# Layer-1 input of a fused GNN kernel: node rows turned to columns by vector-engine block transposes and a DRAM table instead of TensorE transposes

### Which function is being tuned?

```python
h = jnp.maximum(_layernorm(x, axis=-1), 0.0)
# _gnn_ref(h):
h = feature + segment_sum(feature[src], dst, N)       # 50000 x 128
h = jnp.maximum(h @ w1 + b1, 0.0) @ w2 + b2           # 128 -> 512 -> 512
h = jax.nn.elu(h)
h2 = h + segment_sum(h[src], dst, N)                  # 50000 x 512
out = jnp.maximum(h2 @ w3 + b3, 0.0) @ w4 + b4        # 512 -> 512 -> 128
x = x + out
```

### Which lines change?

TensorE's four transposes of each tile's layer-1 input are taken out. `flip_h` on VectorE transposes blocks of 32 x 32 of `agg_in` into `h0`, in chunk 0 of step i for tile i+2; SyncE stores `h0` in four DMAs into `hT_table`, which exchanges the blocks between the partition groups, and loads it back into the new tile `hT`. `upper_hT` and `low_hT` read `hT` through a permuted access pattern instead of bank HB, and stay in chunk 2. ScalarE's next write to `h0` waits for the store. `transpose_out` waits for the edge sum that used bank HB before it.

```diff
--- before.py
+++ after.py
@@ -53,6 +53,7 @@
     W = H + D
     own_table = nc.dram_tensor("own_table", [(TE2 + 1) * P, W], F32).ap()
     key_rows = nc.dram_tensor("key_rows", [TE4 * P], F32).ap()
+    hT_table = nc.dram_tensor("hT_table", [2 * P, ROWS], F32).ap()
     win_rows = nc.dram_tensor("win_rows", [TE4 * P], F32).ap()
 
     ctx = ExitStack()
@@ -83,6 +84,7 @@
         x_in = sb("x_in", [P, 2, SUB * D])
         agg_in = sb("agg_in", [P, 2, SUB * D])
         h0 = sb("h0", [P, 2, SUB * D])
+        hT = sb("hT", [P, ROWS])
         hT_hi = sb("hT_hi", [P, 2, ROWS], F32R)
         hT_lo = sb("hT_lo", [P, 2, ROWS], F32R)
         a1_hi = sb("a1_hi", [P, 2, KC, ROWS], F32R)
@@ -193,7 +195,9 @@
         out_stored = [sem(f"out_stored{q}") for q in range(2)]
         n_stat, var_ready, root_ready, nmr_ready = sem("n_stat"), sem("var_ready"), sem("root_ready"), sem("nmr_ready")
         h0_ready, h1_ready = sem("h0_ready"), sem("h1_ready")
-        hT_ps, hT_hi_ready, hT_lo_ready = sem("hT_ps"), sem("hT_hi_ready"), sem("hT_lo_ready")
+        h_flipped, hT_hi_ready, hT_lo_ready = sem("h_flipped"), sem("hT_hi_ready"), sem("hT_lo_ready")
+        hT_stored = [sem(f"hT_stored{q}") for q in range(2)]
+        hT_loaded = [sem(f"hT_loaded{q}") for q in range(2)]
         l1_ps, r1_ready, a1_hi_ready, a1_lo_ready = sem("l1_ps"), sem("r1_ready"), sem("a1_hi_ready"), sem("a1_lo_ready")
         l2_ps, pre2_ready, min2_ready, ex2_ready = sem("l2_ps"), sem("pre2_ready"), sem("min2_ready"), sem("ex2_ready")
         h2_ready, h2_hi_ready, h2_lo_ready = sem("h2_ready"), sem("h2_hi_ready"), sem("h2_lo_ready")
@@ -229,6 +233,14 @@
         def by_chunk(columns):
 
             return columns.rearrange("p (k f a) -> p f k a", f=4, k=KC)
+
+        def permuted(columns):
+
+            return columns.rearrange("p (a j c) -> p j a c", a=4, j=SUB)
+
+        def by_row(columns):
+
+            return columns.rearrange("p (j a c) -> p j a c", a=4, j=SUB)
 
         def apart(engine):
 
@@ -624,12 +636,27 @@
 
             def load_agg(n, q):
 
-                wait(sp, hT_ps, n - 1)
+                wait(sp, h_flipped, n - 1)
 
                 o = min(n + LAG, TE2 - 1) if isinstance(n, int) else n + LAG
                 odd = o % 2 if isinstance(n, int) else q
                 sp.wait_ge(scattered[odd], filled(o, odd))
                 sp.dma_start(agg_in[:, q, :], node_rows(agg_table, n)).then_inc(agg_loaded[q], 16)
+
+            def store_h(n, q):
+
+                sp.wait_ge(h_flipped, n + 1)
+                wait(sp, hT_loaded[q], filled(n, q) - 16)
+                rows = hT_table[q * P:(q + 1) * P, :].rearrange("(b i) c -> i b c", b=4)
+                for a in range(4):
+                    sp.dma_start(rows[:, :, a * P:(a + 1) * P],
+                                 h0[a * Q:(a + 1) * Q, q, :].rearrange("i (b c) -> i b c", b=4))\
+                      .then_inc(hT_stored[q], 16)
+
+            def load_hT(n, q):
+                sp.wait_ge(hT_stored[q], 4 * filled(n, q))
+                wait(sp, hT_lo_ready, n)
+                sp.dma_start(hT[:, :], hT_table[q * P:(q + 1) * P, :]).then_inc(hT_loaded[q], 16)
 
             def store_z(n, q):
                 sp.wait_ge(z_flipped, KC * (n + 1))
@@ -662,12 +689,16 @@
                 edge_part(sp, general_case, zero_and_load, i + E0 + 4, q)
                 if exists(i - 2):
                     store_z(i - 2, q)
+                if exists(i + 2):
+                    store_h(i + 2, q)
                 if exists(i + 4) and not (isinstance(i, int) and i + 4 < 2):
                     load_x(i + 4, q)
                 if exists(i - 2):
                     load_res(i - 2, q)
                 if exists(i + 3):
                     load_agg(i + 3, 1 - q)
+                if exists(i + 2):
+                    load_hT(i + 2, q)
                 if exists(i - 2):
                     store_out(i - 2, q)
                 own_part(sp, general_case, own_store, i - 6, q)
@@ -891,7 +922,7 @@
             def norm(n, q, half):
 
                 act.wait_ge(nmr_ready, n + 1)
-                wait(act, h1_ready, n - 1)
+                wait(act, hT_stored[q], 4 * filled(n, q) - 64)
                 for j in (2 * half, 2 * half + 1):
                     last = act.activation(h0[:, q, j * D:(j + 1) * D], x_in[:, q, j * D:(j + 1) * D], ACT.Relu,
                                           bias=nmr[:, q, j:j + 1], scale=rstd[:, q, j:j + 1])
@@ -899,9 +930,9 @@
                     last.then_inc(h0_ready, 1)
 
             def upper_hT(n, q):
-                act.wait_ge(hT_ps, n + 1)
+                act.wait_ge(hT_loaded[q], filled(n, q))
                 wait(act, l1_ps, KC * (n - 1))
-                act.activation(hT_hi[:, q, :], HB[:, :], ACT.Copy).then_inc(hT_hi_ready, 1)
+                act.activation(by_row(hT_hi[:, q, :]), permuted(hT[:, :]), ACT.Copy).then_inc(hT_hi_ready, 1)
 
             def relu_1(n, c):
                 act.wait_ge(l1_ps, KC * n + c + 1)
@@ -1145,9 +1176,16 @@
                 dve.scalar_tensor_tensor(nmr[:, q, :], mv[:, q, :, 0], -1.0, rstd[:, q, :], ALU.mult, ALU.mult)\
                    .then_inc(nmr_ready, 1)
 
+            def flip_h(n, q):
+
+                dve.wait_ge(h1_ready, n + 1)
+                dve.transpose(h0[:, q, :].rearrange("p (b j a) -> p b j a", b=4, j=SUB),
+                              agg_in[:, q, :].rearrange("p (j b a) -> p b j a", b=4, j=SUB)).then_inc(h_flipped, 1)
+
             def low_hT(n, q):
                 dve.wait_ge(hT_hi_ready, n + 1)
-                dve.tensor_tensor(hT_lo[:, q, :], HB[:, :], hT_hi[:, q, :].bitcast(F32), ALU.subtract)\
+                dve.tensor_tensor(by_row(hT_lo[:, q, :]), permuted(hT[:, :]), by_row(hT_hi[:, q, :].bitcast(F32)),
+                                  ALU.subtract)\
                    .then_inc(hT_lo_ready, 1)
 
             def low_1(n, c, q):
@@ -1200,6 +1238,8 @@
                         flip_z(n, k, q if c == 0 else 1 - q)
                     if c == 0 and exists(i + 3):
                         norm(i + 3, 1 - q)
+                    if c == 0 and exists(i + 2):
+                        flip_h(i + 2, q)
                     if c == 1:
                         edge_part(dve, general_case, edge_stats, o, 1 - q)
                         own_part(dve, general_case, own_add, i - 6, q)
@@ -1272,15 +1312,6 @@
             pe.transpose(X[3][:, 0:NB], b_nat[:, :], ident[0:NB, 0:NB]).then_inc(bias_tr, 1)
             general_case = edges_all(pe, nothing, edge_step)
 
-            def transpose_in(n, q):
-                pe.wait_ge(h1_ready, n + 1)
-                wait(pe, out_ready, n - 4)
-                edge = min(n + E0, TE2 - 1) if isinstance(n, int) else n + E0
-                pe.wait_ge(e_sum_ready, edge + 1)
-                for j in range(SUB):
-                    last = pe.transpose(HB[:, j * P:(j + 1) * P], agg_in[:, q, j * D:(j + 1) * D], ident[:, :])
-                last.then_inc(hT_ps, 1)
-
             def layer1(n, c, q):
                 pe.wait_ge(hT_lo_ready, n + 1)
                 if not isinstance(n, int) or n > 0:
@@ -1317,9 +1348,9 @@
                                      start=(k == 0 and m == 0), stop=(k == KC - 1 and m == 2))
                 last.then_inc(l4_ps, 1)
 
-            def transpose_out(n, last_hT):
+            def transpose_out(n):
                 pe.wait_ge(oT_ready, n + 1)
-                pe.wait_ge(hT_lo_ready, last_hT)
+                pe.wait_ge(e_sum_ready, min(n + E0 + 5, TE2) if isinstance(n, int) else n + E0 + 5)
                 for s in range(SUB):
                     last = pe.transpose(HB[:, s * P:(s + 1) * P], oT[:, s * P:(s + 1) * P], ident[:, :])
                 last.then_inc(o_ps, 1)
@@ -1343,10 +1374,8 @@
                     n, k = behind(i, c)
                     if exists(n):
                         layer4(n, k)
-                    if c == 1 and exists(i + 2):
-                        transpose_in(i + 2, q)
                     if c == 2 and exists(i - 2):
-                        transpose_out(i - 2, i + 3 if exists(i + 2) else T)
+                        transpose_out(i - 2)
                     if c == 3:
                         newest = min(i, T + 1) - 2 if isinstance(i, int) else i - 2
                         edge_part(pe, general_case, edge_product(newest), i + E0 + 3, 1 - q)
```

### What does the profiler show before the change?

The page is one execution under the profiler, slowest core; times in us unless marked ns, Lnnn a source line. Parts: engine busy times, 40 slices in busy tenths (PEclk is TensorE's granted clock), DMA queues, the critical chain, the costliest instruction groups (busy, mean ns, idle before and its releaser), DMA issues.

```text
span 3192.6 us, 54796 instructions
## 1 busy us (share of the span) xinstructions
PE 3089.7 (97%) x14711; PEld 2567.1 (80%) x14711; DVE 2010.9 (63%) x4460; ACT 2145.7 (67%) x3830; POOL 1454.2 (46%) x1294
## 2 busy tenths in 40 slices
PE   2899999999999999999999999999999999996998
PEld 2788888888888888888888888888888888885998
DVE  4556666666666666666666666666666666655997
ACT  3677777777777777777777777777777777653443
POOL 4334444444444444444444444444444444324776
PEclk9999999999999999999999999999999999998999
DMA  4234433344334443344333443334433333327896
GB/s 142 48 87 117 121 104 106 112 121 120 99 104 119 121 117 98 107 121 121 111 101 110 121 121 105 103 113 121 120 100 104 110 112 107 81 82 239 267 265 192
DMA packets 389766, 388.76 MB, mean 122 GB/s; under 512 B 31434, under 2 KB 283360, under 8 KB 389690
## 3 DMA queue, kind: packets, MB, share of 16 engines
q1 hardware_dynamic: 347076, 305.95, 31.9%
q0 software_dynamic: 39200, 76.39, 9.6%
q10 hardware_dynamic: 3414, 5.58, 0.5%
HBM read 189.31 MB, written 199.20 MB: 122 GB/s over the span
## 4 chain that ended last, share of the span: by engine, by line
PE 95%; issue 1%; DMA 1%; POOL 1%; ACTq 0%; ACT 0%; SPq 0%; DVE 0%; POOLq 0%; DVEq 0%
PE bank L1307 33%; PE bank L1297 33%; PE bank L1239 12%; PE bank L1316 8%; PE bank L556 3%; PE bank L546 1%; PE bank L1281 1%; PE bank L1324 1%; DMA own<-in_x,dst_all 0%; PE bank L1267 0%; DMA agg_table<-e_sum,rep_all 0%; DMA own_table<-own 0%; ACTq L829 0%; DMA nat_i<-in_src 0%; PE bank L1266 0%
## 5 line engine op out<-in xcount | busy, mean ns | idle before, releaser
L784 POOL TENSOR_TENSOR h_lo<-h,h_hi 128x512 fp32r<-128x512 f32 x392 | 506.4, 1292 | 1493.8 <-ACT h_hi L927 1493.8
L1297 PE MATMUL bank<-a_hi,w_lo 128*128 128x512 f32 x1568 | 617.5, 394 | 0.0
L1297 PE MATMUL bank<-a_hi,w_hi 128*128 128x512 f32 x1568 | 616.3, 393 | 0.7 <-DVE h L1169 0.7
L1307 PE MATMUL bank<-h_hi,w_lo 128*128 128x512 f32 x1568 | 616.0, 393 | 0.0
L1307 PE MATMUL bank<-h_hi,w_hi 128*128 128x512 f32 x1568 | 613.5, 391 | 0.0
L1297 PE MATMUL bank<-a_lo,w_hi 128*128 128x512 f32 x1568 | 613.1, 391 | 0.0
L1307 PE MATMUL bank<-h_lo,w_hi 128*128 128x512 f32 x1568 | 611.4, 390 | 0.0
L922 ACT ACTIVATE ex<-ex 128x512 f32<-128x512 f32 x392 | 247.8, 632 | 337.6 <-DVE ex L1162 337.6
L927 ACT ACTIVATE h_hi<-h 128x512 fp32r<-128x512 f32 x392 | 247.8, 632 | 298.9 <-DVE h L1169 298.9
L1162 DVE TENSOR_SCALAR ex<-bank 128x512 f32<-128x512 f32 x392 | 270.3, 689 | 212.0 <-ACT bank L917 211.4
L1169 DVE SCALAR_TENSOR_TENSOR h<-ex,bank 128x512 f32<-128x512 f32 x392 | 268.9, 686 | 207.1 <-ACT ex L922 206.2
(11 more groups left out here) (159 smaller groups left out, 5607.1 us busy)
## 6 DMA issues: line engine op xcount, KB each, us to landing
z_table<-z_out SPq DMA_DIRECT2D x392, 256.0 KB, 5.0
own_table<-own SPq DMA_DIRECT2D x98, 320.0 KB, 2.2
x_in<-in_x SPq DMA_DIRECT2D x98, 256.0 KB, 5.3
agg_in<-agg_table SPq DMA_DIRECT2D x98, 256.0 KB, 3.6
x_res<-in_x SPq DMA_DIRECT2D x98, 256.0 KB, 4.4
out<-x_res SPq DMA_DIRECT2D x98, 256.0 KB, 2.1
z_out<-own_table SPq DMA_DIRECT2D x98, 256.0 KB
agg_table<-zeros SPq DMA_DIRECT2D x88, 256.0 KB
```

The costliest lines, as they stand in the source:

```text
L784: pool.tensor_tensor(h2_lo[:, q, c, :], h2[:, c % 2, :], h2_hi[:, q, c, :].bitcast(F32), ALU.subtract)\
L1297: last = pe.matmul(Y[c % 2][:, :], W[2][a][:, k * H + c * P:k * H + (c + 1) * P], A1[b][:, q, k, :], start=(k == 0 and m == 0), stop=(k == ...
L1307: last = pe.matmul(Z[c % 2][:, :], W[3][a][:, k * H + c * P:k * H + (c + 1) * P], H2[b][:, q, k, :], start=(k == 0 and m == 0), stop=(k == ...
```

### How fast was the old version?

| | before |
|---|---|
| median of 3 runs | 3189.68 us |
| the profiled execution's own time | 3194.36 us |
| its span | 3192.6 us |
| TensorE (PE) busy | 3089.7 us (97%) |
| VectorE (DVE) busy | 2010.9 us (63%) |
| ScalarE (ACT) busy | 2145.7 us (67%) |
| GpSimd (POOL) busy | 1454.2 us (46%) |
| PE's share of the chain that ended last | 95% |
| granted TensorE clock, mean | 0.992 |
| DMA, mean over the span | 122 GB/s |

### What happened to the run time?

Run time went up by 8.5%.

The changed kernel took 3463.01 us (median of 4 runs, 3457.48 to 3464.45), the kernel before 3190.72 us beside it; the ratio is 1.085 (95% interval 1.0837 to 1.0864).

The account below looks back on a forecast made before the run. TensorE bounds the kernel before at about 28.6 us a step; the ScalarE, VectorE and GpSimd loop then sets about 31.7 us, 3.9 - 0.8 = 3.1 us longer. Over about 90 steps that is 280 us: 3470 us, range 3385 to 3525.

Parts of the forecast that it names:

- The saving on TensorE: TensorE's path: removing four input transposes saves 0.44 us per tile, 43 us for 98 tiles, which goes into idle time.
- The wait: VectorE, chunk 0 after the norm: stands still 4.7 us for GpSimd's addition of tile i+2, then flips for 0.72 us.
- The loop: Layer 2's chain through ScalarE, VectorE and GpSimd closes on itself: 3.9 us delay less 0.8 us slack, step 3.1 us longer.
- the slack of 0.21 us: Chunk 1: ScalarE waited 0.21 us for TensorE before, counted as part of the about 0.8 us of slack per step.
- The trip through the table: Store and load of the layer-1 input: should land before ScalarE, itself 3.9 us later, asks for it.
- The other side: GpSimd's addition before VectorE's flip, or delay made good within the step: only the saving left, 3146 us; faster given 0.05.

### Why was the prediction right?

The main cause of the loss: the new flip on VectorE (its transpose of 32 x 32 blocks) waits 4.9 us in a step for an addition that GpSimd makes only after three issues of gathers. VectorE's program is in fixed order, so the elementwise chain of layer 2 behind the flip waits too, and the chain leads back to that same addition. With only that wait put into the kernel before, and no flip and no DMA, the time went from 3191.2 to 3391.2 us; with the wait and the flip it was 3453.6 us, of the changed kernel's 3463.0. With the whole change kept and GpSimd's addition moved ahead of the gathers it was 3159.5 us.

The Trainium skill says in "PSUM — Partial Sum Buffer", section "Engine vs sequencer instructions", that the queues of ScalarE, VectorE and GpSimd are strict FIFO. The traces agree: in the 4.90 us ahead of the flip VectorE ran nothing, though the operand of the next low part (ScalarE's high part of layer 3, ended at 1613.40) was there 4.3 us before the flip began.

**The saving on TensorE: right, and not collected.** The prediction took 0.44 us for the four input transposes of a tile. Where TensorE stayed the bound (the flip moved to chunk 2) a step was 0.42 us shorter. In the changed kernel it went into idle time: layer 1 from its first to its last matmul took 3037.4 us, and 3037.9 us with the same wait and flip put into the kernel before, where TensorE still made its transposes.

**The wait: right.** Predicted were 4.7 us of standing still and then 0.72 us of flip. The trace has 4.90 and 0.71. The number could be had from before because both ends of the wait stood in its timeline: the end of the norm on VectorE, and the end of GpSimd's addition. Counted from the start of GpSimd's last low part, the addition ended after 6.33 us before and 6.28 us after. The norm ended after 1.66 and 1.41 us, and this is where the extra 0.2 us of wait come from.

**The loop: right in its path; the sum comes out by errors that cancel.** A longer wait had to pass through the ScalarE, VectorE and GpSimd chain of layer 2, and of its 3.9 us 0.8 us were to be taken up where ScalarE had waited for TensorE. A step has four chunks, 0 to 3, and the starts of ScalarE's bias of layer 3 mark them (the row at 1636.26 opens the next chunk 3). ACT's timeline of after:

```profile
1604.72 0.66 ACT L962 ACTIVATE bank<-bank,b_cols 128x512 f32<-128x512 f32 x1
...
1612.12 0.65 ACT L962 ACTIVATE bank<-bank,b_cols 128x512 f32<-128x512 f32 x1
...
1622.20 0.66 ACT L962 ACTIVATE bank<-bank,b_cols 128x512 f32<-128x512 f32 x1
...
1629.22 0.66 ACT L962 ACTIVATE bank<-bank,b_cols 128x512 f32<-128x512 f32 x1
...
1636.26 0.66 ACT L962 ACTIVATE bank<-bank,b_cols 128x512 f32<-128x512 f32 x1
```

| stretch | before | after | difference | predicted |
|---|---|---|---|---|
| chunk 3 | 8.09 | 7.40 | -0.69 | -0.58 |
| chunk 0 | 6.35 | 10.08 | +3.73 | +3.9 |
| chunk 1 | 6.84 | 7.02 | +0.18 | -0.21 |
| chunk 2 | 7.33 | 7.04 | -0.29 | 0 |
| step | 28.61 | 31.54 | +2.93 | +3.1 |

Chunk 0 came out 0.2 us shorter than the sum had it, mostly because the flip, the two subtractions and the minimum start 0.57 to 0.64 us after each other, less than the 0.65 to 0.71 us that each lasts: they took 2.48 us together, where the sum had 2.65. In chunk 1 the slack of 0.21 us was not given back: VectorE's addition to the gathered rows took 1.25 us, not 0.82, and the bias of the norm behind it waited 0.94 us for GpSimd's inverse root. In chunk 2 there was slack that no bracket of before showed. ScalarE started layer 2's bias 0.45 us after the edge's high part in before and 0.22 us after it in the changed kernel, so 0.23 us of it had been waiting. Chunks 1 to 3 together gave back 0.80 us (0.69 - 0.18 + 0.29), the predicted amount, but not where it was predicted: that the total fits is luck. Over about 90 steps 2.93 us are 264 us, and 262.6 were measured between the first and the last layer-1 matmul, where the prediction had 280. The later start, which it left out, gives 5.4 us back, so part of the 7 us that separate 3470 from 3463 us is luck too.

**The trip through the table: right within a step, its cost at the start left out.** It was to land before ScalarE asks for it. The load is issued at 1622.14, the median of these loads lands 3.9 us later, and ScalarE reads the tile at 1631.59, some 5.5 us after that, with no idle time in front of it. The prediction left out what the trip costs once, when there is nothing to hide it: the first layer-1 matmul starts 5.4 us later.

**The other side:** the prediction gave 3146 us if GpSimd's addition came early enough, as the strongest way to be wrong. Made nearly true by moving that one addition, it gave 3159.5 us; moving the flip instead gave 3156.3. The sum left out the later start of layer 1, 6.3 and 4.9 us in these two kernels.

**How the chain view has to be read here.** The chain that ended last no longer shows TensorE but "issue 41%; POOL 30%", as if GpSimd were the bottleneck with nothing waited for. GpSimd is busy 43% of the time. In the chain in order of time, the stretches called issue are the ones in which, by the view of waits, GpSimd waits for ScalarE's high part:

```profile
1606.10 5.23 issue
1611.36 0.99 POOL h_lo L815
```

```profile
POOL h_lo L815 <- ACT h_hi L958: 185.1, 42, 5.3
ACT ex L953 <- DVE ex L1200: 79.6, 42, 5.1
DVE h L1182 <- POOL agg_in L810: 49.1, 10, 4.9
```

The three lines of the waits (us in total in a window of 330 us, times, longest) name the loop: GpSimd waits for ScalarE, ScalarE for VectorE, VectorE for GpSimd. Here the chain view followed one side of the loop and named that side; the closed ring in the waits was the better sign.

### What carries over to other kernels?

Work moved off the busiest engine onto one with 37% idle time is not free by that figure: ask what the new instruction waits for, where its input is made in the other engine's fixed order, and which chain stands behind it in its own. Put it into a chunk where its input is long ready and the engine is idle (here 3156 us against 3463 us, with the same instructions), or move the producer ahead of what does not need to precede it (3159 us). To forecast a loop, add up the added wait and subtract each wait of that chain for the old bottleneck; idle gaps too short to carry a releaser count as slack as well.

### What did the runs show of the hardware that was not expected?

A tiny operation of VectorE can last as long as GpSimd's addition beside it, and which of the two starts first decides it. With GpSimd's addition moved ahead of the gathers, the norm's last VectorE operation (128x4 elements) took 1.30 us, from 1603.15 to 1604.45, where it takes 0.17 us in the changed kernel; GpSimd's addition ran from 1603.13 to 1604.42. In 87 steps between 300 and 2850 us of that kernel it started 0.01 to 0.18 us after the addition 58 times, took 1.14 to 1.31 us and ended 0.02 to 0.04 us after it. It started 0.01 to 0.02 us ahead of the addition 22 times and took 0.17 us. The other 7 times both have the same start by the profile; it took 0.17 us in six of them and 1.32 us in one.

In the changed kernel VectorE's addition to the gathered rows took 1.25 us, from 1623.02 to 1624.27, where it lasts 0.82 us in the step of before. It began while GpSimd's low part (1622.28 to 1623.59) was running. GpSimd's inverse root behind that low part took 1.64 us, from 1623.54 to 1625.18, where it lasts 1.05 us before. In the step of before VectorE's addition (1625.00 to 1625.82) ran beside the inverse root alone (1624.75 to 1625.80), and neither was longer for it.

The Trainium skill, "SBUF — State Buffer", section "Who interferes with whom", says that GpSimd shares one pair of SBUF ports with VectorE, that a VectorE `tensor_scalar` in a 2-port mode or an operation with two SBUF inputs may need it, and that whoever comes first holds it for the whole instruction. The tiny operation agrees with that: it waits out the addition when it comes second and not when it comes first. The runs do not show that the port is the cause, since nothing was run to separate it. It did not set the outcome: that kernel took 3159.5 us.

TensorE's granted clock was 0.979 over the changed kernel, and 0.982 with the flip alone, against 0.992 before and with the wait alone. TensorE was idle 7% of the middle of the changed kernel (555 to 556 us busy in stretches of 600), and in a window of 330 us ScalarE's bias of layer 2 waited for it once, 0.2 us. So its matmuls were not the bound there, and no part of the 272 us is put down to the clock.
